# Once normalised rows are no longer made from the first transposes but in the projection stage, in a kernel of layer norm, attention and a quantised feed-forward network

### What is the reference?

```python
xn = _layernorm(x)                      # (x - m) / sqrt(v + eps), B, S, D = 4, 2048, 2048
x = x + attn(xn) + ffn(xn)
# attn(X): Xn = layernorm(X) * ln_w + ln_b          (X is already normalised once)
#          Q, K, V = split(Xn @ W_in); rotary embedding on Q and K
#          out = softmax(Q K^T / sqrt(Dh)) V @ W_out;  return out + X
# ffn(h):  g = h @ Wg.T; u = h @ Wu.T; return (silu(g) * u) @ Wd.T   with I = 8192
...
```

### What was edited?

No once normalised row is made from the first transposes: the second reading of each chunk, the row `ri` with its transposes and the five stores go. Chunks of the first two halves use four banks instead of three; ScalarE reads the even chunks and VectorE the odd ones. Tile 7 is scaled half by ScalarE, half by GpSimd; tiles 4 to 6 by GpSimd. GpSimd issues the first weight quarters once tile 3 has landed, and quarters 2 and 3 after all rows; SyncE loads cos and sin in halves and tiles 8 to 15 later. In steps 5 to 17 every piece of columns is normalised into `xn`, copied as F16 by ScalarE into `xnb` and stored to `xns`, and added to x by GpSimd and stored to `xres`; pieces come every five units, not six.

```diff
--- before.py
+++ after.py
@@ -105,13 +105,14 @@
 
 
 
-XR = [14 * 5 + 1 + 6 * i for i in range(16)] + [14 * 12 + 5 + 6 * i for i in range(16)]
-XLOAD = {u - 12: i for i, u in enumerate(XR)}
+XR = [14 * 5 + 1 + 5 * i for i in range(16)] + [14 * 11 + 4 + 5 * i for i in range(16)]
+XLOAD = {u - 4: i for i, u in enumerate(XR)}
+XTAKE = {u + 1: i for i, u in enumerate(XR)}
 XSTORE = {u + 3: i for i, u in enumerate(XR)}
 XMAKE = {u: i for i, u in enumerate(XR)}
 
-WIDE = {14 * 4 + 8: 0, 14 * 11 + 11: 1}
-XSN = [8] * 4
+WIDE = {14 * 4 + 8: 0, 14 * 10 + 10: 1}
+XSN = [16, 16, 0, 0]
 
 
...
-        self.s_xd = [sem(f"s_xd{i}") for i in range(5)]
+        self.s_td = sem("s_td")
+        self.s_xb = sem("s_xb")
+        self.s_xa = sem("s_xa")
+        self.s_xd = [sem(f"s_xd{i}") for i in range(2)]
         self.s_t = {k: sem(f"s_t{k}") for k in (5, 6, 7, 4)}
         self.s_xr = sem("s_xr")
         self.s_xm = sem("s_xm")
@@ -381,39 +379,38 @@
         e.dma_start(out=self.xt[t][:, :], in_=self.d["xb"][t * 128:(t + 1) * 128, :]).then_inc(self.s_in[t % 8], 16)
 
     def load_c(self, e, i, name, dst):
-        e.dma_start(out=dst[:, :], in_=self.d[name][:, :]).then_inc(self.s_const[i // 3], 16)
...
+
+    def load_turn(self, e, b):
+
+        o = 1024 * b
+        for name, dst in (("cosp", self.cos), ("sinp", self.sin)):
+            e.dma_start(out=dst[:, o:o + 1024], in_=self.d[name][:, o:o + 1024]).then_inc(self.s_const[1 + 2 * b], 16)
 
     def first_sync(self, e):
         for t in range(4):
             self.load_x(e, t)
         self.load_c(e, 0, "idf", self.idf)
-        self.load_c(e, 1, "lnwc", self.lnw)
-        self.load_c(e, 2, "lnbc", self.lnb)
+        self.load_c(e, 0, "lnwc", self.lnw)
+        self.load_c(e, 0, "lnbc", self.lnb)
         for t in range(4, 8):
             self.load_x(e, t)
-        self.load_c(e, 3, "pmat", self.pm)
-        self.load_c(e, 4, "cosp", self.cos)
-        self.load_c(e, 5, "sinp", self.sin)
-        self.load_c(e, 6, "gscp", self.gsc)
-        self.load_c(e, 7, "uscp", self.usc)
-        self.load_c(e, 8, "dscp", self.dsc)
+        self.load_c(e, 1, "pmat", self.pm)
+        self.weights_landed(e, 0)
+        self.load_turn(e, 0)
+        self.weights_landed(e, 1)
         e.wait_ge(self.s_tr, 16)
-        for t in (8, 9, 10, 11):
-            self.load_x(e, t)
-        self.spill_x(e, 0, 8, 0, 0, 8)
-        self.spill_x(e, 1, 16, 0, 8, 16)
-        e.wait_ge(self.s_tr, 32)
-        for t in (12, 13):
-            self.load_x(e, t)
-        self.spill_x(e, 3, 28, 1, 8, 14)
-        self.spill_x(e, 2, 31, 1, 0, 8)
-        self.spill_x(e, 4, 32, 1, 14, 16)
-
-    def spill_x(self, e, i, n, q, lo, hi):
-
-        e.wait_ge(self.s_tn, n)
-        e.dma_start(out=self.d["xns"][:, lo:hi, q * 512:(q + 1) * 512],
-                    in_=self.xnst[i][:, :].rearrange("p (c t) -> p c t", t=512)).then_inc(self.s_xd[i], 16)
+        self.load_x(e, 8)
+        self.weights_landed(e, 2)
+        self.load_x(e, 9)
+        self.load_x(e, 10)
+        self.load_c(e, 2, "gscp", self.gsc)
+        self.load_c(e, 2, "uscp", self.usc)
+        self.load_c(e, 2, "dscp", self.dsc)
+
+    def weights_landed(self, e, p):
+        for b in range(4):
+            e.wait_ge(*self.loaded(p, b))
...
         if u in XSTORE:
             i = XSTORE[u]
-            e.wait_ge(self.s_xm, i + 1)
-            e.dma_start(out=self.d["xres"][i % 16, :, i // 16 * 512:i // 16 * 512 + 512], in_=self.xs[i % 4][:, :]
-                        ).then_inc(self.s_xo[i % 4], 16)
+            c, o = i % 16, i // 16 * 512
+            e.wait_ge(self.s_xb, i + 1)
+            e.dma_start(out=self.d["xns"][:, c, o:o + 512], in_=self.xnb[i % 2][:, :]).then_inc(self.s_xd[i % 2], 16)
+            e.wait_ge(self.s_xa, i + 1)
+            e.dma_start(out=self.d["xres"][c, :, o:o + 512], in_=self.xs[i % 2][:, :]).then_inc(self.s_xo[i % 2], 16)
         if u in XLOAD:
             i = XLOAD[u]
-            if i >= 4:
-                e.wait_ge(self.s_xo[i % 4], 16 * (i // 4))
-            if i == 0:
-                self.rows_stored(e)
-            if i in (2, 18):
-
-                e.wait_ge(self.s_bT, 4 if i == 2 else 6)
-            e.dma_start(out=self.xs[i % 4][:, :], in_=self.d["xtp"][i % 16, :, i // 16 * 512:i // 16 * 512 + 512]
-                        ).then_inc(self.s_xl[i % 4], 16)
-
-    def rows_stored(self, e):
-        for i in range(5):
-            e.wait_ge(self.s_xd[i], 16)
+            if i >= 2:
+                e.wait_ge(self.s_xo[i % 2], 16 * (i // 2))
+            e.dma_start(out=self.xs[i % 2][:, :], in_=self.d["xtp"][i % 16, :, i // 16 * 512:i // 16 * 512 + 512]
+                        ).then_inc(self.s_xl[i % 2], 16)
...
     def half_tensor(self, e, q):
-
-        e.wait_ge(self.s_bt, 4 * q + 4)
-        if q:
-            e.wait_ge(self.s_ri, 1)
-        for i in range(4):
-            m = e.transpose(self.pmi[:, i * 128:(i + 1) * 128], self.bt[0][i][:, :], self.idf[:, :])
-        m.then_inc(self.s_bT, 1)
-        e.wait_ge(self.s_xra, 2 * q + 2)
-        e.wait_ge(self.s_xrp, 2 * q + 2)
+        e.wait_ge(self.s_xra, 2 + q)
+        e.wait_ge(self.s_xrp, (2, 6)[q])
         for n in range(16 * q, 16 * q + 16):
             self.chunk_tensor(e, n)
 
     def pst(self, n):
-        return self.bank[(6, 7, 4)[n % 3]] if n < 32 else self.bank[6 + n % 2]
+        return self.bank[4 + n % 4] if n < 32 else self.bank[6 + n % 2]
+
+    def evicted(self, e, n):
+
+        if n < 32:
+            e.wait_ge(self.s_te, (n + 2) // 2)
+            e.wait_ge(self.s_td, (n + 1) // 2)
+        else:
+            e.wait_ge(self.s_te, n - 15)
 
     def chunk_tensor(self, e, n):
         q, c = n // 16, chunk_of(n)
-        if 3 <= n < 32:
-            e.wait_ge(self.s_te, n - 2)
-            e.wait_ge(self.s_tn, n - 2)
+        if 4 <= n < 32:
+            e.wait_ge(self.s_td if n % 2 else self.s_te, (n - 4) // 2 + 1)
         elif 32 <= n < 34:
-            e.wait_ge(self.s_te, 32)
-            e.wait_ge(self.s_tn, 32)
+            self.evicted(e, 31)
         elif n >= 34:
-            e.wait_ge(self.s_te, n - 1)
+            self.evicted(e, n - 2)
...
         if b == 0 and s == 0 and g == 0:
-            if k == 1:
-                e.wait_ge(self.s_te, 16)
+            if k in (1, 2):
+                self.evicted(e, 7 if k == 1 else 15)
             elif k == 3:
-                e.wait_ge(self.s_te, 32)
-            elif k != 2:
+                self.evicted(e, 31)
+            else:
                 e.wait_ge(self.s_t[k], 4)
...
         for t in range(4):
             self.stats_vector(e, t)
-        self.stats_vector(e, 4)
-        self.rows_vector(e, 0, 4)
-        self.stats_vector(e, 5)
-        self.rows_vector(e, 4, 8)
-        self.stats_vector(e, 6)
-        self.rows_vector(e, 8, 12)
-        self.stats_vector(e, 7)
-        self.rows_vector(e, 12, 16)
+        for t in range(4, 8):
+            self.stats_vector(e, t)
+            for n in (4 * t - 15, 4 * t - 13):
+                self.chunk_vector(e, n)
+        for p in range(4):
+            self.chunk_vector(e, 17 + 4 * p)
+            self.chunk_vector(e, 19 + 4 * p)
+            self.sum_rows(e, 0, 5, p)
+            self.sum_rows(e, 0, 6, p)
         for p in range(2):
             self.sum_weights(e, p, 6)
-        for p in range(4):
-            self.rows_vector(e, 16 + 4 * p, 20 + 4 * p)
-            self.sum_rows(e, 0, 5, p)
-            self.sum_rows(e, 0, 6, p)
+
+    def chunk_vector(self, e, n):
+
+        q, c = n // 16, chunk_of(n)
+        k, o = ((1, 2), (4, 3))[q][c // 8], c % 8 * 512
+        e.wait_ge(self.s_tr, n + 1)
+        if n == 1:
+            e.wait_ge(self.s_const[0], 48)
+        e.tensor_scalar(self.X[0][XOP[k]][:, o:o + 512], self.pst(n)[:, :], self.lnw[:, c:c + 1], self.lnb[:, c:c + 1],
+                        ALU.mult, ALU.add).then_inc(self.s_td, 1)
...
-    def rows_vector(self, e, lo, hi):
-        for n in range(lo, hi):
-            if n % 16 == 0:
-                e.wait_ge(self.s_ri, n // 16 + 1)
-            e.wait_ge(self.s_te, n + 1)
-            q, c = n // 16, chunk_of(n)
-            i = q * 2 + (c >= 8) + (q and c >= 14)
-            o = 512 * (c - (0, 8, 0, 8, 14)[i])
-            e.tensor_mul(self.xnst[i][:, o:o + 512], self.pst(n)[:, :], self.ri[:, :]).then_inc(self.s_tn, 1)
...
     def rest_vector(self, e, i):
 
-        t = self.xs[i % 4]
-        e.wait_ge(self.s_xl[i % 4], 16 * (i // 4 + 1))
-        e.wait_ge(self.s_bT, 2 + 2 * (i // 16) + 2)
-        e.tensor_mul(t[:, :], t[:, :], self.prow[0][:, :]).then_inc(self.s_xr, 1)
+        e.wait_ge(self.s_xl[i % 2], 16 * (i // 2 + 1))
+        e.wait_ge(self.s_bT, 2 * (i // 16) + 2)
+        if i:
+            e.wait_ge(self.s_xb, i)
+            e.wait_ge(self.s_xa, i)
+        e.tensor_mul(self.xn[:, :], self.xs[i % 2][:, :], self.prow[0][:, :]).then_inc(self.s_xr, 1)
         e.wait_ge(self.s_xr, i + 1)
```

(145 more changed lines are left out.)

5 lines of the change are left out of this document (removed).

### What did one profiled run look like?

One profiled execution on the slowest core, in us unless ns is written; L12 is line 12 of the kernel. 1 busy time (PEld: TensorE's weight loads), 2 busy tenths in 40 slices (PEclk: granted clock), 3 DMA queues, 4 the chain that ended last, 5 costly groups with the idle time before them and its releaser, 6 DMA issues.

```text
span 2226.3 us, 37551 instructions; the slowest of 8 cores (2197.9 to 2226.3 us)
## 1 busy us (share of the span) xinstructions
PE 2100.7 (94%) x10280; PEld 1047.9 (47%) x10426; DVE 1713.9 (77%) x1992; ACT 1029.7 (46%) x1553; POOL 1115.4 (50%) x658
## 2 busy tenths in 40 slices
PE   3589999999999999999999999999999999999998
PEld 2334754666574444444444444444444444444443
DVE  5575536536547799988978999888888659999996
ACT  6245513222224555555555555555552026566663
POOL 2265326535323555555555555545553416666665
PEclk8797889999999999999999999999999999999999
DMA  9655245546684465663334333423227843545454
GB/s 267 185 105 112 70 97 126 131 96 150 115 225 145 110 170 138 156 146 108 110 125 139 119 111 122 135 91 128 98 95 221 258 140 115 161 142 173 161 179 189
DMA packets 135463, 315.13 MB, mean 142 GB/s; under 512 B 12768, under 2 KB 78432, under 8 KB 123488
## 3 DMA queue, kind: packets, MB, share of 16 engines
q1 hardware_dynamic: 121056, 279.15, 38.7%
q0 software_dynamic: 14208, 33.56, 10.8%
HBM read 270.72 MB, written 83.89 MB: 159 GB/s over the span
## 4 chain that ended last, share of the span: by engine, by line
PE 75%; DVE 11%; issue 7%; DMA 4%; ACT 1%; DVEq 0%; SPq 0%; POOL 0%; ACTq 0%; POOLq 0%
PE bank L889 27%; PE bank L1007 15%; PE bank L793 12%; PE bank L787 8%; PE bank L959 4%; PE bank L907 4%; PE bank L928 3%; DMA xns<-xnst 1%; PE bank L740 1%; DMA dw<-dwq 1%; DVE bank L1315 1%; DVE hop L1362 1%; DVE wsum L1342 1%; PE bank L915 1%; DVE wsum L1334 1%
## 5 line engine op out<-in xcount | busy, mean ns | idle before, releaser
L889 PE MATMUL bank<-X,wsum 128*128 128x512 f16 x2048 | 495.7, 379 | 9.3 <-ACT cb L1693 6.7
L1677 ACT ACTIVATE ebig<-bank,biasc 128x512 bf16<-128x512 f32 x512 | 336.9, 686 | 335.8 <-PE bank L907 333.5
L1007 PE MATMUL bank<-hb,dw 128*128 128x512 bf16 x1756 | 386.0, 379 | 6.5 <-DVE out_acc L1487 2.9
L889 PE MATMUL bank<-X,raw 128*128 128x512 f16 x1536 | 373.9, 379 | 9.3 <-DVE cb L1353 3.5
L793 PE MATMUL bank<-X,ws 128*128 128x512 f16 x1344 | 325.9, 399 | 17.4 <-DVE ws L1112 12.0
L889 PEld LDWEIGHTS bank<-X,wsum 128*128 128x128 f16 x2048 | 199.9, 98 | 257.0 <-issue 22.2
L1898 POOL TENSOR_TENSOR tsum<-tsum,ebig 128x2048 f32<-128x2048 f32 x64 | 269.7, 4214 | 82.0 <-ACT ebig L1677 82.0
L1007 PEld LDWEIGHTS bank<-hb,dw 128*128 128x128 f16 x1792 | 174.7, 98 | 217.8 <-issue 9.0
L889 PEld LDWEIGHTS bank<-X,raw 128*128 128x128 f16 x1536 | 149.5, 98 | 195.8 <-issue 20.8
L793 PEld LDWEIGHTS bank<-X,ws 128*128 128x128 f16 x1344 | 135.5, 102 | 187.8 <-issue 69.6
L787 PE MATMUL bank<-ws,X 128*128 128x256 f16 x1792 | 213.7, 284 | 4.4 <-DVE ot L1188 4.1
(11 more groups left out here) (138 smaller groups left out, 2999.9 us busy)
## 6 DMA issues: line engine op xcount, KB each, us to landing
raw<-guq SPq DMA_DIRECT2D x64, 1024.0 KB, 6.7
dw<-dwq SPq DMA_DIRECT2D x64, 512.0 KB, 5.0
hops<-hop SPq DMA_DIRECT2D x32, 896.0 KB, 3.5
hb<-hops SPq DMA_DIRECT2D x56, 512.0 KB, 7.8
ws<-wip POOLq DMA_DIRECT2D x96, 256.0 KB, 7.3
xt<-xb SPq DMA_DIRECT2D x16, 1024.0 KB, 10.2
vd<-ot SPq DMA_DIRECT2D x64, 128.0 KB, 2.6
xs<-xtp SPq DMA_DIRECT2D x32, 256.0 KB, 4.3
```

What stands on the lines that cost most here:

```text
L889: mm = e.matmul((two if k in (2, 7, 4) else one)[:, :], src[:, o + c * 128:o + c * 128 + 128], self.xop[XOP[k]][:, c * 512:c * 512 + 512], ...
L1007: mm = e.matmul((two if k in (2, 7, 4) else one)[:, :], self.dw[m % 8][:, o + c * 128:o + c * 128 + 128], self.hb[r % 2][k][:, c * 512:c * ...
L1677: e.activation(self.ebig[:, kb * 512:kb * 512 + 512], self.psc[n % 2][:, :], AF.Exp, bias=self.biasc[:, c:c + 1], scale=SCALE).then_inc(se ...
```

### What were the times without the change?

| | |
|---|---|
| median of 3 runs | 2211.39 us (2209.4 to 2213.63) |
| profiled execution, span of its slowest core | 2226.3 us (cores 2197.9 to 2226.3) |
| TensorE busy | 2100.7 us, 94% |
| VectorE busy | 1713.9 us, 77% |
| ScalarE busy | 1029.7 us, 46% |
| GpSimd busy | 1115.4 us, 50% |
| transposes L740, 0 to 130 us | 27.2 us busy, 20.7 us idle ahead of them |

### What did the forecast say?

It took the order of the first 122 us, not TensorE's work, to bound the kernel. 26 us back there less 3 us for later waits made 23 us less, 2188 us, range 2175 to 2205.

### What happened to the run time?

The edit cost 0.6% of the run time.

The kernel became slower: 2224.75 us (2219.74 to 2230.87, 4 runs) against 2210.62 us (2209.4 to 2213.63, 4 runs), a ratio of 1.006 with a 95% interval of 1.0042 to 1.0078. The profiled execution after has a slowest core of 2218.2 us (core 5), and unless said otherwise core 5 is compared with core 5. Where one die ran at a lower granted clock than the other and took longer, as in the profiled execution before (0.971 against 0.986) and in every execution on the chip of the first three experiments (0.94 at most, the kernel before included), the cores of the other die are taken.

The account below looks back on a forecast made before the run.

Parts of the forecast that it names:

- The head: First 122 us: without second eviction, scale row with its transposes and five stores, 26 us less.
- the transposes' wait for VectorE: Transposes at L740 wait 20.0 us for VectorE to read banks into once normalised rows; 14 us expected back.
- the wait for weight sums: Units at L793 wait 12.0 us for weight sums, late because GpSimd was held; 9 us expected back.
- an earlier start and the first wait for row sums: Start of TensorE's chunks and first wait for row sums: 3 us more expected back.
- The later stages: 32 pieces get a copy, an addition and two stores, every five units; engines have room, 3 us charged for waits.
- The slower way that was named: Copies ahead of ScalarE's bank reads hold TensorE, later weight loads the fifth unit: about 2220 us; chance of slower 0.08.

Follow-up runs that it names:

- the first three experiments: After, buffer freed once read: 2300.98 us; before, two buffers, loads 4 units ahead, every five units: 2323.49 us, every six: 2337.11 us; beside 2312.84 us before.

### Why was the prediction wrong?

**Main cause of the outcome.** The forecast was 23 us less, 2188 us; measured were 2224.75 us, 14.1 us more than before. The change issues the loads of the column pieces 4 units ahead of their use and not 12 (a unit is one of the 14 groups of matmuls of a projection step, some 1.9 us), and turns them through two buffers and not four. Some of these transfers of 256 KB, which come behind bursts of weight loads, take 10 us and more to land (on core 5 of the changed kernel up to 10.6 us for a load and 14.4 us for the store that must free its buffer first); 12 units (13.6 to 29.7 us from issue to use) hid that, 4 units (3.0 to 10.9 us) do not. VectorE then stands still in the middle of its order, its answers to TensorE come late (in the stretch of core 5 TensorE waited 16.3 us for `rs`, 2.6 before, and 15.6 us for `mx`, 6.9 before), and the stretch from projection step 6 to the gate stage grows from 372.7 to 410.7 us. That is 38.0 us, more than the 35.5 us that the head, all that comes ahead of projection step 1, gains. With the lead alone cut to 4 units in the kernel before, its four buffers kept, VectorE waited 46.9 us for column loads and the stretch took 406.0 us. With the changed kernel's lead put back to 12 (in three buffers, normalising in place, the residual store reading HBM) the stretch took 377.0 us and the kernel 0.9776 of the time before. Slow landings of stores and of loads both count: on core 5 of the changed kernel SyncE stood 64.1 us ahead of column loads for stores to land, yet with that wait taken away, at the same lead, VectorE waited 56.1 us, as good as the 57.7 us of the changed kernel, now mostly for loads that landed slowly themselves.

**The head, forecast at 26 us less: right in kind, too small.** The forecast took the gain from waits alone: 14 us of the transposes' wait for VectorE, 9 us of the wait for weight sums, 3 us from an earlier start and the first wait for row sums. Step 1 starts at 90.4 us and not at 125.9 us, 35.5 us less. On core 5 the transposes wait 8.5 us for VectorE where they waited 22.5 us, 14.0 us back as forecast; on core 0, from whose 20.0 us the forecast was made, they wait 9.4 us, and 10.6 us are back. The waits for weight sums of core 5 fell from 10.8 to 6.6 us (5.6 and 1.0), 4.2 us back and not 9. The wait of 3.5 us for row sums is gone, but the first matmul starts at 25.9 us and not earlier (24.2 before). What the sum put at nothing is TensorE's busy time. Core 5 before, then after, from the start to step 1 (the window and its length, busy us of TensorE's matmuls and weight loads, VectorE, ScalarE and GpSimd, then granted clock, DMA share, GB/s):

```profile
0.00:124.30 124.30, 61.89 (x262) 34.05 (x263) 75.79 (x122) 53.26 (x101) 40.86 (x40) 0.82 0.78 210
```

```profile
0.00:90.90 90.90, 48.84 (x254) 29.74 (x255) 69.17 (x105) 34.90 (x70) 42.87 (x38) 0.92 0.78 195
```

With eight small transposes fewer TensorE was busy 13.1 us less. The granted clock (1.00 is 2.4 GHz, 0.50 is 1.2 GHz) rose from a mean of 0.82 to 0.92: in the three windows of 20 us from 60 to 120 us it had been 0.83, 0.74 and 0.66, with long gaps between the units; after, it was 0.72, 1.00 and 0.89. With the gaps a part of the slow matmuls went too.

**The later stages, charged with 3 us: the step that failed.** It argued from busy time (TensorE 583 of 600 us, VectorE 422) that there was room for 32 copies and additions. There was, and for the added work 3 us were a fair charge: with all of it in place and the lead restored, the stretch was 4.3 us longer than before. But the same diff moved the loads from `u - 12` to `u - 4` and cut four buffers to two, and the prediction put nothing down for that: it never asked how long such a load takes to land, or the store that frees its buffer. The rows were there in the kernel before: on core 5 column loads with a median of 3.8 us and a longest of 16.6 us, and a longest store of 17.6 us. Four units are about 7.6 us of TensorE's time, by 1.89 us for the eight matmuls of one in the timeline. The term was 38 us, not 3.

**Clock.** Of the longer stretch on core 5, 32.3 us is idle time of TensorE and 12.7 us is the same matmuls at a lower granted clock, which fell behind the long waits. Windows of core 5 after, with the same columns:

```profile
477.00:492.00 15.00, 15.00 (x72) 6.71 (x70) 4.77 (x8) 5.68 (x11) 11.19 (x10) 1.00 1.03 168
492.00:510.00 18.00, 8.66 (x32) 3.31 (x31) 10.95 (x14) 3.33 (x6) 9.49 (x7) 0.81 0.43 122
```

In the second one TensorE stood still for 8 us ahead of a square sum, and the mean granted clock of the window is 0.81.

**The slower way that was named: its time came near, its reason did not hold.** It gave about 2220 us, for copies that stand in ScalarE's order and a fifth unit held near 85 us. The fifth unit started at 65 us, and with every copy in place the kernel was 2.2% faster than the kernel before once the loads were early. That 2224.75 us lie near 2220 is luck.

**Why the landings are slow.** From 477 to 492 us, behind eight weight quarters that GpSimd had issued in 4.3 us, its queue had 86.0% of the DMA time and a 256 KB store of the other queue took 14.4 us. The Trainium skill, page "DMA: Bandwidth & Descriptors", section "Issuing engines are not separate DMA queues", says that transfers of all issuing engines run on the same 16 DMA engines and interleave; the trace agrees, with packets of both queues in that stretch (86.0% and 17.4% of the 16 engines' time) and that store's 14.4 us against a shortest landing of 2.1 us. Of the 128 column loads and stores of core 5 in the kernels before and after together, 19 were issued within 6 us behind four or more weight quarters and took 7.6 to 17.6 us, median 9.6; the other 109 had a median of 3.4 us, though some of them took up to 12.2 us. The bursts were not spread out or moved in any run, so that they cause every slow landing is read from the trace and not tested.

**What was tested and fell.** That it is enough to take the store's landing out of the way of the two buffers: with the buffers freed by the reader and not by the store, VectorE still waited 56.1 us and the stretch took 413.5 us. That the closer spacing is the cause: in the kernel before, pieces every five units left the stretch at 373.7 us. That the added copies and additions are: without any of them, two buffers and the lead of 4 units took the kernel before to 398.8 us at every five units and 405.6 us at every six.

### What carries over to other kernels?

When a diff changes how far ahead a load is issued, or how many buffers it turns through, compare the new lead with the longest landing of that transfer in the trace, and of the store that frees its buffer, not with the median: here 12 units covered 16.6 us and 4 units did not. Room on every engine says nothing of this: here a piece that VectorE takes once in five units held it up to 11.6 us, and with it TensorE. A gain at the head of a kernel can be given back entirely in a later stage, so cut both traces at the same milestones before reasoning on the total.

### What did the runs show of the hardware?

On core 5 of the kernels before and after, a transfer of 256 KB issued by SyncE took 2.1 us in the best case, and 11.5 to 17.6 us in the eight cases where GpSimd had issued six to eight weight loads of 256 KB in the 6 us ahead of it. Freeing its buffer sooner only exposed that: a column load issued behind such a burst then took 18.1 us itself.
